# An attention and expert kernel on eight cores: loads of later batches by tile, and all engine orders laid anew

## The edit

Batches 1 to 3 had one load of 1 MB each for the context and for x; now each is four loads of 256 KB, one for every tile, with a semaphore each, and what reads a tile waits for that tile alone. The loads stand as separate units in the sync queue. The buffers are the same. A context tile is overwritten as soon as the same tile of the batch before has been split into high and low part, where the old load waited for all four tiles; for x of batch 3, which lives in the context's buffer, it is the same. All orders (TensorE with its banks, ScalarE, VectorE, GpSimd, sync) are laid anew by a replay of the program in which small VectorE operations wait for GpSimd instructions that are under way. The set of units is the same on every engine, except for the added loads. Of the orders the diff shows the first line of TensorE's, the part of VectorE's around the statistics of batches 2 and 3, and the sync queue's.

```diff
--- before
+++ after
...
 PE_ORDER = """
-KT:0.0@4 VT:0.0@0 KT:0.1@4 KT:0.2@4 KT:0.3@4 VT:0.1@0 XT:0.0@4 XT:0.1@5 VT:0.2@0 XT:0.2@5 XT:0.3@4 VT:0.3@0
+KT:0.0@4 KT:0.1@4 VT:0.0@0 KT:0.2@4 KT:0.3@4 VT:0.1@0 XT:0.0@4 VT:0.2@0 XT:0.1@6 XT:0.2@5 XT:0.3@4 VT:0.3@0
...
 DVE_ORDER = """
...
-SUM:1.3 Kl:2.3 SCd:1.0 SUM:1.5 ST:2.0 SUM:1.6 ST:2.1 ST:2.2 ST:2.3 SUM:1.7 MO:2.0 SUM:1.9 SCd:1.1 ST:3.0
-SUM:1.10 SUM:1.11 ST:3.1 ST:3.2 ST:3.3 SUM:1.13 SUM:1.14 SCd:1.2 SUM:1.15 Ql:2.0 MX:2.0 SCd:1.3 MX:2.1 Ql:2.1
-Ql:2.2 MX:2.2 Ql:2.3 X1:1.0 MX:2.3 X1:1.1 S2:1.0 S2:1.1 M2:1.0 X1:1.2 MX:2.4 X1:1.3 S2:1.2 S2:1.3 MX:2.5 M2:1.1
...
+SUM:1.3 Kl:2.3 SCd:1.0 ST:2.0 SUM:1.5 SUM:1.6 ST:2.1 ST:2.2 ST:2.3 MO:2.0 SUM:1.7 SCd:1.1 SUM:1.9 SUM:1.10
+SUM:1.11 ST:3.0 SUM:1.13 SUM:1.14 SUM:1.15 SCd:1.2 Ql:2.0 MX:2.0 SCd:1.3 MX:2.1 Ql:2.1 Ql:2.2 MX:2.2 X1:1.0
+S2:1.0 MX:2.3 Kl:3.0 Ql:2.3 X1:1.1 S2:1.1 M2:1.0 MX:2.4 X1:1.2 X1:1.3 S2:1.2 S2:1.3 MX:2.5 M2:1.1 MX:2.6 MX:2.7
+ST:3.1 NG:2.0 MX:2.8 ST:3.2 MX:2.9 ST:3.3 MX:2.10 Kl:3.1 GA:1.0 GD:1.0 MO:3.0 GM:1.0 GM:1.1 MX:2.11 GM:1.2
...
 SP_ORDER = """
-LC:0.0 LK:0.0 LB:0.0 LK:0.1 LC:0.1 LX:0.0 LV:0.0 LK:0.2 LC:0.2 LK:0.3 LC:0.3 LX:0.1 LX:0.2 LX:0.3 LV:0.1 LQ:0.0
-LV:0.2 LV:0.3 LQ:0.1 LQ:0.2 LI:0.0 LS:0.0 LX:1.0 LC:1.0 LQ:0.3 SKK:0.0 LO:0.0 LR:0.0 L1:0.0 L2:0.0 SKQ:0.0
-TX:1.0 SKK:0.1 RD:0.0 LC:2.0 TX:1.1 TX:1.2 TX:1.3 SKQ:0.1 RD:0.1 SKQ:1.0 SKK:1.0 SKK:1.1 LC:3.0 SKQ:1.1 TY:0.0
-TY:0.1 RD:1.0 TY:0.2 TY:0.3 SO:0.0 SO:0.1 SO:0.2 SO:0.3 RD:1.1 LX:2.0 LX:3.0 TX:2.0 TX:2.1 TX:2.2 TX:2.3 SKQ:2.0
-SKK:2.0 TY:1.0 TY:1.1 TY:1.2 RD:2.0 TY:1.3 SKK:2.1 SKQ:2.1 RD:2.1 TX:3.0 TX:3.1 SO:1.0 TX:3.2 TX:3.3 SKQ:3.0
-SKK:3.0 SO:1.1 RD:3.0 SO:1.2 SKQ:3.1 SKK:3.1 SO:1.3 TY:2.0 TY:2.1 RD:3.1 TY:2.2 TY:2.3 SO:2.0 SO:2.1 SO:2.2
-SO:2.3 SO:3.0 SO:3.1 SO:3.2 SO:3.3
+LV:0.0 LC:0.0 LK:0.0 LC:0.1 LK:0.1 LC:0.2 LK:0.2 LX:0.0 LX:0.1 LB:0.0 LV:0.1 LC:0.3 LK:0.3 LX:0.2 LX:0.3 LV:0.2
+LQ:0.0 LI:0.0 LX:1.0 LC:1.0 LV:0.3 LQ:0.1 LX:1.1 LX:1.2 LQ:0.2 LX:1.3 LC:1.1 LC:1.2 SKK:0.0 LQ:0.3 LS:0.0 LO:0.0
+LC:1.3 L2:0.0 LR:0.0 L1:0.0 SKK:0.1 SKQ:0.0 RD:0.0 LC:2.0 TX:1.0 SKQ:0.1 LC:2.1 LC:2.2 TX:1.1 RD:0.1 TX:1.2
+TX:1.3 LC:2.3 SKQ:1.0 SKK:1.0 SKK:1.1 LC:3.0 LC:3.1 TY:0.0 LC:3.2 TY:0.1 TY:0.2 RD:1.0 TY:0.3 LC:3.3 SKQ:1.1
+SO:0.0 SO:0.1 SO:0.2 RD:1.1 SO:0.3 LX:2.0 LX:2.1 LX:2.2 LX:2.3 LX:3.0 SKK:2.0 TX:2.0 TX:2.1 TX:2.2 TX:2.3 LX:3.1
+LX:3.2 SKQ:2.0 LX:3.3 SKK:2.1 TY:1.0 TY:1.1 TY:1.2 TY:1.3 RD:2.0 SKQ:2.1 TX:3.0 SO:1.0 RD:2.1 TX:3.1 SO:1.1
+TX:3.2 TX:3.3 SKK:3.0 SO:1.2 SKQ:3.0 SO:1.3 RD:3.0 SKK:3.1 SKQ:3.1 TY:2.0 TY:2.1 RD:3.1 TY:2.2 TY:2.3 SO:2.0
+SO:2.1 SO:2.2 SO:2.3 SO:3.0 SO:3.1 SO:3.2 SO:3.3
 """
@@ -299,8 +300,8 @@
         SMALLS = 4
         ln_const, ones_set, unit_row_set = (count(n, 0) for n in ("ln_const", "ones_set", "unit_row_set"))
         bo_ps, bo_ready = count("bo_ps", 0), count("bo_ready", 0)
-        x_in = [count(f"x_in{b}", 0) for b in range(B)]
-        ctx_in = count("ctx_in", DMA)
+        x_in = {(b, n): count(f"x_in{b}_{n}", 0) for b in range(1, B) for n in range(TT)}
+        ctx_in = [count(f"ctx_in{n}", DMA) for n in range(DT)]
         STACK_DMAS = 3 * HT
         k_stack_in = [count(f"k_stack_in{n}", STACK_DMAS * DMA) for n in range(2)]
         q_stack_in = [count(f"q_stack_in{n}", STACK_DMAS * DMA) for n in range(2)]
@@ -403,17 +404,17 @@
                     sp.dma_start(x_buf[0][:, n, :], x_tiles[0][:, n, :]).then_inc(first_x_in[n].sem, DMA)
                 elif kind == "LX":
                     if b == LAST:
-                        sp.wait_ge(ctxT_hi_s.sem, ctxT_hi_s.at(b, DT))
-                        sp.wait_ge(ctxT_lo_s.sem, ctxT_lo_s.at(b, DT))
+                        sp.wait_ge(ctxT_hi_s.sem, ctxT_hi_s.at(b, n + 1))
+                        sp.wait_ge(ctxT_lo_s.sem, ctxT_lo_s.at(b, n + 1))
                     elif b >= 2:
                         sp.wait_ge(out_stored.sem, out_stored.at(b - 2, TT * DMA))
-                    sp.dma_start(x_home[b][:, :, :], x_tiles[b]).then_inc(x_in[b].sem, DMA)
+                    sp.dma_start(x_home[b][:, n, :], x_tiles[b][:, n, :]).then_inc(x_in[b, n].sem, DMA)
                 elif kind == "LC" and b == 0:
                     sp.dma_start(ctx_buf[:, n, :], ctx_tiles[0][:, n, :]).then_inc(first_ctx_in[n].sem, DMA)
                 elif kind == "LC":
-                    sp.wait_ge(ctxT_hi_s.sem, ctxT_hi_s.at(b - 1, DT))
-                    sp.wait_ge(ctxT_lo_s.sem, ctxT_lo_s.at(b - 1, DT))
-                    sp.dma_start(ctx_buf[:, :, :], ctx_tiles[b]).then_inc(ctx_in.sem, DMA)
+                    sp.wait_ge(ctxT_hi_s.sem, ctxT_hi_s.at(b - 1, n + 1))
+                    sp.wait_ge(ctxT_lo_s.sem, ctxT_lo_s.at(b - 1, n + 1))
+                    sp.dma_start(ctx_buf[:, n, :], ctx_tiles[b][:, n, :]).then_inc(ctx_in[n].sem, DMA)
                 elif kind in ("LK", "LV"):
                     load_rows(kind[1].lower(), n)
                 elif kind == "LQ":
@@ -588,7 +589,7 @@
                     if b == 0:
                         act.wait_ge(first_ctx_in[n].sem, DMA)
                     else:
-                        act.wait_ge(ctx_in.sem, ctx_in.at(b - 1, DMA))
+                        act.wait_ge(ctx_in[n].sem, ctx_in[n].at(b - 1, DMA))
                         act.wait_ge(v_ps.sem, v_ps.at(b - 1, TT))
                         act.wait_ge(k_ps.sem, k_ps.at(b - 1, DT))
                     act.activation(ctxT_hi[:, n, :], ctx_buf[:, n, :], ACT.Copy).then_inc(ctxT_hi_s.sem, 1)
@@ -826,7 +827,7 @@
                     if b == 0:
                         dve.wait_ge(first_x_in[n].sem, DMA)
                     else:
-                        dve.wait_ge(x_in[b].sem, DMA)
+                        dve.wait_ge(x_in[b, n].sem, DMA)
                     dve.bn_stats(stats[0][:, n, :], x_home[b][:, n, :]).then_inc(stats1.sem, 1)
                 elif kind == "MO":
                     if b >= 1:
```

More of the change, by code:

```diff
@@ L66 @@
-W2b:3.2@7 W2a:3.3@6 W2b:3.3@6
+PV:0.2@7 S:0.7@2 S:0.8@4 S:0.9@0 MT:0.1@2 PV:0.3@7 S:0.10@2 S:0.11@0 S:0.12@4 PV:0.4@6 PV:0.5@6 S:0.13@0
+S:0.14@4 S:0.15@2 DEN:0.0@7 PV:0.6@6 S:0.16@0 S:0.17@4 PV:0.7@6 S:0.18@0 S:0.19@2 Qa:1.0@5 Qb:1.0@5 PV:0.8@6
+DEN:0.1@0 S:0.20@4 Qa:1.1@7 S:0.21@0 S:0.22@2 Qb:1.1@7 S:0.23@4 B:1.0@0 PV:0.9@6 PV:0.10@6 PV:0.11@6 S:0.24@0
+S:0.25@4 Qa:1.2@6 S:0.26@0 Qb:1.2@6 S:0.27@2 S:0.28@0 DEN:0.2@5 PV:0.12@7 PV:0.13@7 B:1.1@0 S:0.29@4 Va:2.0@6
+S:0.30@4 PV:0.14@7 Vb:2.0@6 S:0.31@2 Va:2.1@5 PV:0.15@7 B:1.2@0 Vb:2.1@5 DEN:0.3@7 Qa:1.3@4 B:1.3@0 Qb:1.3@4
@@ new lines @@
+OP:0.0@5 B:1.4@0 OP:0.1@6 PO:0.0@5 PO:0.1@6 OP:0.2@4 B:1.5@0 OP:0.3@5 PO:0.2@4 PO:0.3@5 B:1.6@0 Va:2.2@4
+Ka:2.0@7 Vb:2.2@4 B:1.7@0 Kb:2.0@7 Ka:2.1@6 B:1.8@0 Kb:2.1@6 Ka:2.2@5 B:1.9@0 MT:1.0@7 Va:2.3@4 Vb:2.3@4
+B:1.10@0 Kb:2.2@5 S:1.0@6 W1a:0.0@4 B:1.11@0 LG:0.0@7 W1b:0.0@4 S:1.1@0 W1a:0.1@6 B:1.12@0 W1a:0.2@7 W1b:0.1@6
+GT:0.0@5 W1b:0.2@7 GB:0.0@4 GB:0.1@5 B:1.13@0 GB:0.2@6 W1a:0.3@7 W1b:0.3@7 GB:0.3@4 B:1.14@0 W2a:0.0@5 W2a:0.1@4
+S:1.2@6 B:1.15@0 W2b:0.0@5 W2b:0.1@4 W2a:0.2@1 W2b:0.2@1 S:1.3@4 S:1.4@2 MT:1.1@0 PV:1.0@7 S:1.5@4 W2a:0.3@6
@@ new lines @@
+S:1.6@2 W2b:0.3@6 S:1.7@0 S:1.8@2 Ka:2.3@4 Kb:2.3@4 S:1.9@2 PV:1.1@7 PV:1.2@7 DEN:1.0@0 PV:1.3@7 S:1.10@0
+S:1.11@6 PV:1.4@2 S:1.12@4 S:1.13@0 S:1.14@4 PV:1.5@2 S:1.15@0 S:1.16@4 S:1.17@0 S:1.18@6 PV:1.6@2 S:1.19@0
+S:1.20@6 S:1.21@4 PV:1.7@2 S:1.22@0 DEN:1.1@3 S:1.23@6 PV:1.8@5 S:1.24@6 S:1.25@0 PV:1.9@5 S:1.26@2 PV:1.10@5
+S:1.27@0 PV:1.11@5 Ka:3.0@7 S:1.28@0 PV:1.12@2 S:1.29@4 PV:1.13@2 Kb:3.0@7 S:1.30@0 S:1.31@4 PV:1.14@2 PV:1.15@2
+DEN:1.2@4 Qa:2.0@5 Qb:2.0@5 Qa:2.1@6 B:2.0@0 DEN:1.3@4 Qb:2.1@6 B:2.1@0 Qa:2.2@5 Qb:2.2@5 Qa:2.3@4 B:2.2@0
@@ new lines @@
+OP:1.0@6 PO:1.0@6 B:2.3@0 Qb:2.3@4 OP:1.1@5 PO:1.1@5 OP:1.2@6 B:2.4@0 OP:1.3@5 PO:1.2@6 PO:1.3@5 Va:3.0@4
+B:2.5@0 Va:3.1@6 Va:3.2@7 B:2.6@0 Vb:3.0@4 Vb:3.1@6 B:2.7@0 Vb:3.2@7 Va:3.3@5 B:2.8@0 Vb:3.3@5 Ka:3.1@6 MT:2.0@7
+B:2.9@0 Kb:3.1@6 W1a:1.0@7 B:2.10@0 S:2.0@4 W1b:1.0@7 LG:1.0@5 S:2.1@0 W1a:1.1@6 S:2.2@2 W1a:1.2@5 W1b:1.1@6
+GT:1.0@2 W1b:1.2@5 GB:1.0@4 GB:1.1@7 B:2.11@0 W1a:1.3@6 W1b:1.3@6 GB:1.2@5 GB:1.3@4 B:2.12@0 W2a:1.0@7 S:2.3@4
+W2a:1.1@6 B:2.13@0 W2b:1.0@7 W2b:1.1@6 PV:2.0@5 B:2.14@0 W2a:1.2@4 S:2.4@6 W2b:1.2@4 S:2.5@2 S:2.6@0 W2a:1.3@4
@@ new lines @@
+S:2.7@6 W2b:1.3@4 S:2.8@6 B:2.15@0 PV:2.1@5 S:2.9@6 PV:2.2@5 S:2.10@0 S:2.11@2 PV:2.3@5 PV:2.4@0 S:2.12@2
+MT:2.1@7 DEN:2.0@1 S:2.13@4 S:2.14@6 PV:2.5@0 S:2.15@2 PV:2.6@0 S:2.16@4 S:2.17@6 PV:2.7@0 S:2.18@4 PV:2.8@7
+DEN:2.1@1 S:2.19@2 S:2.20@0 S:2.21@4 S:2.22@2 PV:2.9@7 S:2.23@4 Qa:3.0@6 Qb:3.0@6 B:3.0@0 S:2.24@4 PV:2.10@7
+PV:2.11@7 B:3.1@0 S:2.25@4 Qa:3.1@6 S:2.26@4 B:3.2@0 Qb:3.1@6 DEN:2.2@4 B:3.3@0 Ka:3.2@6 Qa:3.2@7 B:3.4@0
+S:2.27@4 Qb:3.2@7 Kb:3.2@6 B:3.5@0 Ka:3.3@7 S:2.28@4 B:3.6@0 Kb:3.3@7 PV:2.12@5 B:3.7@0 S:2.29@6 PV:2.13@5
@@ new lines @@
+S:2.30@6 PV:2.14@5 MT:3.0@3 S:2.31@6 B:3.8@0 Qa:3.3@4 S:3.0@6 PV:2.15@5 S:3.1@2 S:3.2@6 Qb:3.3@4 B:3.9@0
+DEN:2.3@7 OP:2.0@5 B:3.10@0 PV:3.0@6 OP:2.1@4 B:3.11@0 PO:2.0@5 PO:2.1@4 OP:2.2@7 S:3.3@0 S:3.4@4 B:3.12@0
```

(35 more changed lines are left out.)

112 lines of the change are left out of this document (25 added, 87 removed).

## The program it belongs to

```python
def layer(x, ctx):                                   # x, ctx: (32, 512, 512) f32
    q = heads(layernorm(x) @ Wq.T + bq)              # 16 heads of 32
    k, v = heads(ctx @ Wk.T + bk), heads(ctx @ Wv.T + bv)
    p = softmax(q @ k.T / sqrt(32))
    x = x + merge(p @ v) @ Wo.T + bo
    n = layernorm(x)
    logits = n @ Wg.T + bg                           # 8 experts, the best 2 taken
    gates = softmax(top_2(logits))
    h = gelu(einsum("nd,erd->enr", n, W1))           # R = 64
    return x + sum(gates * 2.0 * einsum("enr,edr->ned", h, W2)[best_2])
```

## Where the time went without the edit

| | us |
|---|---|
| median of 3 runs | 486.91 (483.53 to 487.08) |
| the profiled execution | 484.91 |
| its span on the slowest core (core 5) | 483.1 |
| spans of the other cores | 478.0 to 481.4 |
| PE busy | 447.4 (93%) |
| DVE busy | 392.3 (81%) |
| ACT busy | 281.2 (58%) |
| POOL busy | 210.8 (44%) |
| "issue" in the chain that ended last | 8% of the span |

### One profiled run, no edit

The page is one execution under the profiler, slowest core; times in us unless marked ns, Lnnn a source line. Parts: engine busy times, 40 slices in busy tenths (PEclk is TensorE's granted clock), DMA queues, the critical chain, the costliest instruction groups (busy, mean ns, idle before and its releaser), DMA issues.

```text
span 483.1 us, 7279 instructions; the slowest of 8 cores (478.0 to 483.1 us)
## 1 busy us (share of the span) xinstructions
PE 447.4 (93%) x2580; PEld 163.8 (34%) x2580; DVE 392.3 (81%) x423; ACT 281.2 (58%) x383; POOL 210.8 (44%) x221
## 2 busy tenths in 40 slices
...
GB/s 217 306 256 150 164 142 37 75 1 38 103 170 128 1 15 89 161 0 88 1 66 110 92 86 0 24 87 12 99 67 23 99 75 45 1 0 2 45 32 99
DMA packets 54163, 38.71 MB, mean 80 GB/s; under 512 B 30816, under 2 KB 45280, under 8 KB 54128
## 3 DMA queue, kind: packets, MB, share of 16 engines
...
...
## 4 chain that ended last, share of the span: by engine, by line
PE 53%; DVE 23%; issue 8%; POOL 6%; ACT 6%; DMA 3%; SPq 0%; ACTq 0%; DVEq 0%; POOLq 0%
PE banks L936 13%; PE banks L937 12%; PE banks L938 12%; DVE maxima L857 8%; DVE shared L873 7%; PE banks L1075 5%; PE banks L1085 4%; PE banks L1054 3%; POOL ln_tmp L482 3%; PE banks L1093 2%; ACT shared L676 2%; DMA xT<-xn 2%; DVE stats L896 1%; POOL xn L530 1%; ACT xn L585 1%
## 5 line engine op out<-in xcount | busy, mean ns | idle before, releaser
L857 DVE TENSOR_REDUCE maxima<-banks 128x4 f32<-128x2048 f32 x64 | 146.4, 2287 | 18.3 <-PE banks L1054 17.5
L676 ACT ACTIVATE shared<-banks 128x1024 f32<-128x1024 f32 x128 | 125.9, 1024 | 45.2 <-PE banks L1075 43.5
L873 DVE TENSOR_TENSOR shared<-shared 128x2048 f32<-128x2048 f32 x48 | 115.3, 2408 | 14.3 <-PE banks L1085 7.4
L1075 PE MATMUL banks<-q_stack,k_stack 97*128 97x512 f16 x256 | 73.2, 392 | 15.8 <-ACT shared L676 12.2
L1085 PE MATMUL banks<-shared,v_buf 128*32 128x512 f32 x512 | 66.9, 620 | 0.8 <-ACT shared L676 0.5
L519 POOL TENSOR_TENSOR o_buf<-den_blocks,o_buf 128x512 f32<-128x512 f32 x16 | 31.3, 1956 | 54.0 <-DVE den_blocks L886 49.4
L523 POOL TENSOR_TENSOR o_lo<-o_buf,o_hi 128x512 f16<-128x512 f32 x16 | 22.1, 1381 | 49.4 <-ACT o_hi L691 49.4
L1075 PEld LDWEIGHTS banks<-q_stack,k_stack 97*128 97x128 f16 x256 | 19.6, 98 | 70.3 <-ACT shared L676 38.1
L482 POOL TENSOR_TENSOR ln_tmp<-ln_tmp,minus_half 128x2 f32<-128x2 f32 (+1 forms) x36 | 19.0, 528 | 38.8 <-DVE ln_tmp L754 36.9
L538 POOL TENSOR_TENSOR shared<-shared 128x512 f16<-128x512 f32 x12 | 13.7, 1156 | 41.3 <-ACT shared L731 41.3
L1054 PE MATMUL banks<-k_buf,q_buf 32*128 32x512 f16 x256 | 26.1, 388 | 5.3 <-DVE maxima L857 3.7
...
## 6 DMA issues: line engine op xcount, KB each, us to landing
...
```

The source lines that it names most:

```text
L676: act.activation(probs(s)[:, 2 * pr:2 * pr + 2, :], banks[:, bank:bank + 2, :], ACT.Exp, scale=EXP_SCALE).then_inc(exp_done.sem, 1)
L857: dve.tensor_reduce(maxima[:, HT * g:HT * g + HT, qt], banks[:, bank:bank + HT, :], AX_X, ALU.max)\
L873: dve.tensor_tensor(probs(TT * g), probs(TT * g), probs(n), ALU.add).then_inc(sum_s.sem, 1)
L1075: last = pe.matmul(banks[:, bank + j, :], k_stack[0:STACK + 1, h, P * kt:P * kt + P], q_stack[0:STACK + 1, h, :], start=True, stop=True)
```

## Measured

Slower: a run takes 0.82% more time than it did.

The changed kernel took 490.69 us (median of 8 executions) beside 487.0 us for the kernel before on the same chip: a ratio of 1.0082, with a 95% interval of 1.0044 to 1.0121, about 4 us slower. On another chip it was 489.47 against 483.05 us, 1.0116 (1.0082 to 1.0149). In some executions the cores of one die run at a lower granted clock and take several per cent longer; the ratios leave these out, so they are not exactly the quotients of the medians. The prediction said 483.5 us.

A forecast was written before the change was run, and what follows sets the result against it. The prediction took TensorE to bound the kernel, with at most about 36 us idle. It summed 486.9 - 5 (reordering) + 0.5 (start) + 1 (missed wait) to about 483.5 us, range 476 to 490.5.

The forecast's parts named there:

- TensorE bounds the kernel: Whole kernel: PE busy 447.4 of 483.1 us, no matmul added or removed, at most about 36 us idle to be had.
- 5 us gained in the middle: Idle in 200 to 220 and 340 to 380 us, together 10.3 us: new orders return 5 us of it.
- the moments of batch 2: Around 205 us: moments one row sum earlier, worth about 2.3 us, perhaps sparing a 1 us VectorE and GpSimd collision.
- similar moves elsewhere: Other places, not named one by one: reorderings like that of batch 2's moments should return 1 to 3 us.
- the added issues: Sync queue: 18 more DMA issues at about 0.4 us each, cost 0 because the queue mostly waits anyway.
- The start: Kernel start: value weights ahead of the context and key rows may push the first matmul back by 0.5 us.
- a wait of 1 to 2 us that the replay missed ... 1 us lost: Somewhere on the in-order engines, all orders being new: one missed wait of 1 to 2 us, counted as 1 us lost.
- a batch's context lands long before it is used: Context loads: data arrives well before use, so the loads by tile spare little.
- The prediction's strongest case against itself: In-order queues: two or three exponentials or maxima too early each hold TensorE 2 us, middle gain not realised, about 490 us.

## Looking back

### Why the prediction was wrong, and where it was right

**The main cause.** The change was predicted to save 3.4 us and cost about 4 (a ratio of 1.0082), 5.6 on a second chip (1.0116). The new orders gained about 6 us in the middle and lost about 12 us at two other places. With the old orders up to 130 us and from 368 us on, and the new ones between, the kernel took 477.46 us, 0.9874 of the time before (0.9839 to 0.9909). With all orders new it took 489.47 us on the same chip, 1.0116. The difference, 12.0 us, is what the new front and the new end cost. The two losses add up: with the old orders at the front alone the ratio was 0.9990 and at the end alone 0.9978 (both on a third chip), so taking the new front into the kernel with both old ends adds 0.0104 and taking the new end adds 0.0116, together 1.0094 where 1.0082 and 1.0116 were measured.

**The front costs about 5 us, and three places in the sync queue carry it.** The old orders up to about 36 us alone gave a ratio of 0.9998 (another chip, each beside the kernel before), 5.7 us under 1.0116 and 4 under 1.0082. Moving three loads of the changed kernel gave nearly the same, in steps. With the last query weights and the last context tile of batch 1 ahead of the twelve copies that build the first key stack, the ratio was 1.0061 (1.0025 to 1.0096); with the bias and triangle rows ahead of the 1 MB expert weights too, 1.0013 (0.9983 to 1.0043, a fourth chip). That last step moved the rows and nothing else. The path by which the late tile reaches TensorE is in the trace of the changed kernel (core 2; the brackets give the wait and what ended it):

```profile
45.41 0.63 ACT L595 ACTIVATE ctxT_hi<-ctx_buf 128x512 f16<-128x512 f32 x1 [2.98 <-DMA ctx_buf<-ctx]
46.11 1.16 POOL L515 TENSOR_TENSOR ctxT_lo<-ctx_buf,ctxT_hi 128x512 f16<-128x512 f32 x1 [4.03 <-ACT ctxT_hi L595]
47.22 1.16 POOL L495 TENSOR_TENSOR wq_lo<-shared,wq_hi 128x512 f16<-128x512 f32 x1
47.32 0.39 PE L937 MATMUL banks<-wv_hi,ctxT_hi 128*128 128x512 f16 x1 [1.90 <-POOL ctxT_lo L515]
```

ScalarE waited 2.98 us for the tile, GpSimd 4.03 us behind it, TensorE 1.90 us. GpSimd then splits the last query weights (it ends at 48.38 us), the expert load that waits for this buffer goes at 48.46, and the second key stack comes right behind the next one: its twelve copies took 11.6 us (mean of eight cores) where they took 8.4 with the old orders in front, on the same chip. With the two loads moved, on this core, the split ended at 45.09 us and the load went at 45.16. The copy of batch 0's row maxima comes behind them all. Beside the kernel with the old orders at both ends, on the same chip, it began 6.6 us later, and with it the exponentials, and the row maxima blocks of batch 0 ended 6.0 us late. With two loads moved the copy was 4.6 us late, with three 1.9 (another chip, so good to about a microsecond). The rows' part is separated: moving them took the second stack's copies from 11.6 to 8.7 us in the mean, and from 13.18 to 8.05 us on one core. How the rest divides between GpSimd and the expert loads was not.

**The end costs 5 to 7 us.** The new order up to 368 us with the old one behind it gave 0.9978 (0.9946 to 1.001) where all new gave 1.0082 and 1.0116 in two sets. The trace puts 5.1 us of it between the last row maxima of batch 3 and its first residual add (51.9 us against 46.8 with both old ends, means of eight cores on one chip). About 2.5 of these are the gate logits of batch 2, which stood ahead of ready score matmuls while their transposes were under way; with them moved behind those scores this stretch was only 2.7 us too long and the median 487.41 us. Their share is clear in the trace and not in the ratio (1.0093, 1.0064 to 1.0121, against 1.0116, 1.0082 to 1.0149). It holds a lower clock too: on one core, behind waits of 2.1 and 2.5 us, the granted clock of TensorE fell to half (1.2 GHz) for 3.4 and 6.8 us, and from 400 to 420 us it was 0.74 in the mean; with the logits moved it was 1.00. The runs do not separate the wait from the clock behind it. The rest of the end's loss fits a 0.25 us copy of row maxima on ScalarE that stood behind a layer norm waiting 5.35 us for GpSimd, and held TensorE 2.0 us; the old order had this copy ahead of the layer norm. With the new end TensorE waited 1.8 to 2.2 us for these maxima on every core, with the old end on none. That placement was not tried by itself; it is argued from the trace.

**Right: TensorE bounds the kernel, and about 36 us idle is what can be had.** Its busy time stayed (447.4 and 449.0 us), and the idle time went from 35.7 to 40.3 us.

**Right, and nearly in size: 5 us gained in the middle.** Of this, 3.3 us were put on the moments of batch 2, 2.3 for standing one row sum earlier and 1 for leaving a collision. With the old orders a 128x4 operation of VectorE took 1.14 us, ending with a GpSimd instruction; in the new middle it took 0.27 us, and on one core the inverse deviation was done 2.8 us earlier, 1.7 by the earlier start and 1.1 by a shorter chain. Over the eight cores it was 1.9 us earlier, counted from the last row maxima of batch 1. TensorE's busy time in 205 to 235 us rose from 22.45 to 28.49 us on that core and from 26.1 to 28.4 in the mean. As a whole the middle gained about 6 us, 1.7 us of extra cost for the tile loads already taken off. Between the last maxima of batch 1 and those of batch 2, 2.7 us were gained, and nearly as much again up to those of batch 3 (2.4 us). For this second part the prediction had only "similar moves elsewhere", 1 to 3 us. A candidate is the inverse deviation of batch 3, which stands earlier in GpSimd's new order and was ready 3.9 us after its moments began instead of 13.8 (means of eight cores); no run tries it by itself. On GpSimd the collision was not spared but exchanged: with the old orders a multiplication that takes 0.20 us alone took 2.35 us, now a power that takes 1.02 us alone takes 2.94. The Trainium skill, page "SBUF — State Buffer", section "SBUF: two separate sides", states that a port pair shared by VectorE and GpSimd is locked for the whole of an instruction, by a GpSimd operation or, against one that reads SBUF, by a VectorE one with two inputs in SBUF, whichever starts first, and that the other is blocked. The traces agree: before the change the small VectorE operation ended with the subtract of GpSimd that had begun 0.85 us before it (206.71 and 206.69 us), and in the changed kernel the power on GpSimd, begun 0.22 us into a row sum, ended 0.87 us after it (216.50 and 215.63 us), which is nearly the 1.02 us that it takes alone.

**Slightly under: the added issues, said to cost 0.** With loads by tile in the places of the whole ones, and all orders old, the kernel took 484.92 us, 1.0035 (1.0006 to 1.0064) of the time before: 1.7 us, 0.3 to 3.1. The argument, that the sync queue mostly waits, counted the issues. What tile loads brought besides is that one tile of a batch could be placed far behind the others, and the new order did so.

**The start, said to cost 0.5 us at the first matmul.** The first matmul came at 8.29 us instead of 5.78, 2.5 us later (2.1 in the mean of the cores), because its weights' low part was late. By the first row maxima only 0.8 us of this was left (mean of the cores, the two first profiles), and the kernel with three loads moved keeps this start and came to 1.0013. So the size was off and the conclusion, that this costs little, about held.

**The step that failed: "a wait of 1 to 2 us that the replay missed ... 1 us lost".** It was a flat allowance for everything the new orders might do wrong, with no row behind it, and what it stood for measured about 12 us: 5 at the front, 5 to 7 at the end. The diff had it in sight: the sync queue went from `LC:1.0 LQ:0.3 SKK:0.0` to `SKK:0.0 LQ:0.3 LS:0.0 LO:0.0 LC:1.3`, so that the last query weights (LQ:0.3) and a context tile of the next batch (LC:1.3) stand behind the twelve stack copies (SKK:0.0) that wait for the keys. The prediction looked at where the loads were split and not at what they stood behind; it said that a batch's context lands long before it is used, and in the new order ScalarE waited 2.98 us for this tile. With the measured sizes put in, 6 us gained and 12 lost, the sum is 486.9 - 6 + 12 = 492.9 us, 2 us above the 490.69 measured; gain and losses are from a second chip, and each is uncertain by about 0.3%, or 1.5 us.

**The other side.** The prediction's strongest case against itself gave about 490 us, and that is the time that came, but by another way. It spoke of two or three exponentials or maxima placed too early, and of a gain in the middle not realised. The gain was realised; what held TensorE were loads placed too late in the sync queue, gate logits placed too early on TensorE, and by the trace a copy of row maxima placed too late on ScalarE. So the agreement of this number is luck. So is the nearness to no change, which had been given the largest chance (0.42 for within 1%): 1.0082 lies in it, but as what is left of a gain of 6 us and losses of 12. The range ended at 490.5, 0.2 below the result.
